# Four graph layers in one kernel: the seam from layer 0 to layer 1 rebuilt, and layer 2 taken by groups of columns

**Profiler page.** How to read it: one execution, slowest core, us unless ns; L and a number is a source line. 1 busy time by engine, 2 the same in 40 slices (tenths; PEclk the granted TensorE clock), 3 DMA queues, 4 the chain that set the end, 5 groups by cost and what they waited for, 6 DMA issues and landing times.

```text
span 993.8 us, 17974 instructions
## 1 busy us (share of the span) xinstructions
PE 888.3 (89%) x6998; PEld 333.9 (34%) x6998; DVE 717.7 (72%) x1158; ACT 542.7 (55%) x941; POOL 536.8 (54%) x662
## 2 busy tenths in 40 slices
PE   6899999999999999999999289999969669999950
PEld 5733222222222222222224222233333234556630
DVE  3555557888788788888874778411669658999977
ACT  2589666666666666666663177001130248888830
POOL 3267659889898988989882100000000017778832
PEclk9979999999999999999999579999959966999995
DMA  8572111121211111021000000000000000000000
GB/s 171 134 140 41 54 58 41 37 70 24 76 37 59 42 47 61 22 78 35 20 18 12 1 1 1 1 1 1 1 1 1 1 0 1 1 1 1 1 1 21
DMA packets 23035, 32.64 MB, mean 33 GB/s; under 512 B 14587, under 2 KB 14715, under 8 KB 21926
## 3 DMA queue, kind: packets, MB, share of 16 engines
q1 hardware_dynamic: 20646, 23.11, 7.8%
q0 software_dynamic: 2304, 8.39, 4.7%
HBM read 38.58 MB, written 1.29 MB: 40 GB/s over the span
## 4 chain that ended last, share of the span: by engine, by line
PE 74%; DVE 19%; issue 4%; ACT 2%; DMA 1%; DVEq 0%; POOL 0%; ACTq 0%
PE ps L1275 23%; PE ps L1285 11%; PE ps L1423 8%; PE ps L1262 6%; DVE big L498 5%; PE ps L1254 4%; PE ps L1371 3%; PE ps L1449 3%; PE ps L1485 3%; PE ps L1131 2%; DVE big L847 2%; DVE big L495 2%; PE ps L1457 1%; PE ps L1242 1%; DVE big L632 1%
## 5 line engine op out<-in xcount | busy, mean ns | idle before, releaser
L632 DVE COPY_PREDICATED big<-mask,ps 128x512 f32<-128x512 uint8 x512 | 341.5, 729 | 113.8 <-PE ps L1262 110.1
L441 POOL TENSOR_SCALAR big<-big 128x512 f32<-128x512 f32 x512 | 355.8, 714 | 74.5 <-PE ps L1285 72.5
L998 ACT ACTIVATE ps<-ps 128x512 f32<-128x512 f32 x512 | 268.6, 583 | 141.8 <-PE ps L1254 141.5
L1275 PE MATMUL ps<-big 128*32 128x512 f32 x2048 | 253.7, 600 | 0.0
L467 POOL TENSOR_TENSOR big<-big 128x512 f32<-128x512 f32 x34 | 56.3, 1657 | 266.3 <-ACT big L1081 266.3
L1285 PE MATMUL ps<-big 128*32 128x512 f32 x1024 | 134.5, 597 | 0.0
L1254 PE MATMUL ps<-op_r,op_l 18*128 18x512 bf16 x512 | 111.7, 384 | 3.9 <-DVE big L632 2.2
L1275 PEld LDWEIGHTS ps<-big 128*32 128x32 f32 x2048 | 53.8, 109 | 119.8 <-issue 110.4
L1485 PE MATMUL ps<-big 66*128 66x512 f32 (+3 forms) x160 | 74.6, 605 | 1.3 <-DVE big L819 1.3
L1262 PE MATMUL ps<-op_r,op_l 9*128 9x512 bf16 x512 | 74.7, 388 | 0.7 <-ACT ps L998 0.5
L498 DVE TENSOR_TENSOR big<-big,mask 128x1024 f32<-128x1024 f32 (+4 forms) x72 | 66.9, 956 | 5.3 <-ACT big L1023 3.8
(11 more groups left out here) (277 smaller groups left out, 1093.3 us busy)
## 6 DMA issues: line engine op xcount, KB each, us to landing
big<-max_scratch SPq DMA_DIRECT2D x8, 1024.0 KB, 4.8
big<-rden_scratch SPq DMA_DIRECT2D x30, 256.0 KB, 3.3
big<-in_adj_dram POOLq DMA_DIRECT2D x12, 512.0 KB, 9.4
op_l<-split_scratch SPq DMA_DIRECT2D x56, 36.0 KB
op_r<-split_scratch SPq DMA_DIRECT2D x56, 36.0 KB
work<-in_adj_dram POOLq DMA_DIRECT2D x2, 512.0 KB, 13.3
h_nat<-in_adj_dram POOLq DMA_DIRECT2D x2, 512.0 KB, 11.8
x_nat<-in_x_dram SPq DMA_DIRECT2D x1, 512.0 KB, 5.1
```

The source lines that it names most:

```text
L441: pool.tensor_scalar(ring[:, k % RING, :], vrow[:, head % 2, i0:i0 + HALF], HUGE, g0[:, head, jt:jt + 1], ALU.min, ALU.max).then_inc(s["ba ...
L632: dve.copy_predicated(ring[:, k % RING, :], mask[:, jt, i0:i0 + HALF], ps[:, slot("tile", k), :])\
L998: act.activation(ps[:, at_slot, :], ps[:, at_slot, :], ACT.Relu, scale=-1.0).then_inc(s["relus"], 1)
L1275: m = pe.matmul(ps[32 * w:32 * (w + 1), MAIN, :], vp[:, head, jt + w // 2, 32 * (w % 2):32 * (w % 2 + 1)], ring[:, (u + w // 2) % RING, :] ...
```

**Starting point.**

| what | value |
|---|---|
| time, median of 3 runs | 990.64 us (990.62 to 991.81) |
| the profiled execution, its own time | 995.63 us |
| its span in the trace | 993.8 us |
| TensorE busy | 888.3 us (89%) |
| VectorE busy | 717.7 us (72%) |
| chain that ended last | PE 74%, DVE 19%, issue 4%, ACT 2%, DMA 1% |
| mean granted TensorE clock | 0.931 |

**Task.**

```python
h = relu(layernorm(x));  x = x + L0(h, adj)     # 8 heads of attention, softmax over 2048 columns
h = relu(layernorm(x));  x = x + L1(h, adj)     # x is (2048, 64), adj (2048, 2048)
h = relu(layernorm(x));  x = x + L2(h, adj)
h = relu(layernorm(x));  x = x + L3(h, adj)

def _layernorm(x, eps=1e-05):
    m = x.mean(-1);  v = x.var(-1)
    return (x - m) / sqrt(v + eps)

def L1(h, adj):                                  # start of layer 1
    h = h - h.mean(-1);  h = h / max(norm(h), 1e-12)
    k = h @ w_k;  q = h @ w_q                    # (2048, 8) each
    scores = k @ q.T / sqrt(8)
    a = adj * softmax(scores);  a = a / a.sum(-1)
    return (a + a@a/2 + (a@a)@(a@a)/12 ...) @ h  # K_TAYLOR = 4, done as repeated products with h

def L2(h, adj):
    Wh = h @ W
    e = leaky_relu((Wh @ a1)[:, None] + (Wh @ a2)[None, :], 0.2)
    return elu(softmax(where(adj > 0, e, -9e15)) @ Wh)
```

**Modification.** At the seam, the two folds that bring the transposed sums back to rows take a centred identity (identity minus 1/64) and one more column that gives the row's mean; `x`'s own mean is taken out in the middle of layer 0. The folds of `accT` are issued ahead of the last aggregations, and the last two blocks are folded one by one, so that row tiles 0 to 11 go ahead of 12 to 15. TensorE turns the raw Relu, not the scaled one; the key and query weights are centred by a matmul, and the root is multiplied into the key and query products. GpSimd subtracts the mean from `h`, scales it, and gives `x` its mean back. In layer 2 the order becomes column half, then row tile, and the first half is turned back within the second. Some scratch moves from `work` to the space of `vrow`.

```diff
# VectorE, before and in the middle of layer 0's loop
-            dve.reduce_sum(fold2[:, D:D + 1], ident[:, 0:P:32], AX.X).then_inc(s["fold_ready"], 1)
+            ts(fold2[:, 0:D], fold2[:, 0:D], -1.0 / D, None, ALU.add)
+            dve.memset(fold2[:, D:DA], 1.0 / D)
+            for w in range(2):
+                ts(cent[:, w * D:(w + 1) * D], ident[0:D, 0:D], -1.0 / D, None, ALU.add)
+            dve.reduce_sum(fold2[:, DA:DX], ident[:, 0:P:32], AX.X).then_inc(s["fold_ready"], 1)
...
                     link(tt(x[:, :, :], x[:, :, :], pb[:, :].unsqueeze(1).to_broadcast([P, NT, D]), ALU.add))
+                    link(dve.reduce_sum(stat[:, 0, :], x[:, :, :], AX.X))
+                    ts(stat[:, 7, :], stat[:, 0, :], 1.0 / D, None, ALU.mult)
+                    link(dve.scalar_tensor_tensor(work[:, :, :], bc(stat[:, 0, :]), -1.0 / D, x[:, :, :], ALU.mult, ALU.add))
# VectorE, after the loop
-            link(tt(x[:, :, :], x[:, :, :], ps[:, 0:2, :].rearrange("p b (t d) -> p (b t) d", d=D), ALU.add))
...
-            dve.scalar_tensor_tensor(work[:, :, :], bc(stat[:, 0, :]), -1.0 / D, x[:, :, :], ALU.mult, ALU.add)\
-                .then_inc(s["centered"], 1)
...
-            tt(work[:, :, :], work[:, :, :], bc(stat[:, 2, :]), ALU.mult).then_inc(s["h_ready"], 1)
+            def add_rows(n):
+                bank, t0 = 4 + n, NT - 2 * TB + n * TB
+                rden = small[:, 48 + n * TB:48 + (n + 1) * TB]
+                dve.wait_ge(s["last_den"], n + 1)
+                link(dve.reciprocal(rden, ps[:, 5 + 2 * n, 0:TB]))
+                dve.wait_ge(s["last_rows"], n + 1)
+                for t in range(t0, t0 + TB):
+                    j = t - t0
+                    r = dve.scalar_tensor_tensor(work[:, t, :], ps[:, bank, j * DA:j * DA + D], rden[:, j:j + 1], work[:, t, :],
+                                                 ALU.mult, ALU.add)
+                link(r)
+                of = GROUPS[n]
+                ts(yr[:, of, :], work[:, of, :], 0.0, None, ALU.max).then_inc(s["relu_ready"], 1)
...
+            link(tt(kq.rearrange("p (u w e) -> p w u e", w=2, e=2 * E),
+                    ps[:, 6:8, 0:KQ // 2].rearrange("p w (u e) -> p w u e", e=2 * E),
+                    stat[:, 2, :].rearrange("p (u w) -> p w u", w=2).unsqueeze(3).to_broadcast([P, 2, NT // 2, 2 * E]), ALU.mult))
# GpSimd
-            pool.tensor_copy(h[:, :, 0:D], work[:, :, :]).then_inc(s["h_copied"], 1)
+            pool.wait_ge(s["means"], 1)
+            pool.tensor_tensor(h[:, :, 0:D], yr, bc(y_mean), ALU.subtract).then_inc(s["h_copied"], 1)
+            pool.wait_ge(s["scaled"], 1)
+            pool.tensor_tensor(h[:, :, 0:D], h[:, :, 0:D], bc(stat[:, 2, :]), ALU.mult).then_inc(s["h_copied"], 1)
...
+            pool.tensor_tensor(x[:, :, :], work[:, :, :], bc(stat[:, 7, :]), ALU.add).then_inc(s["x_back"], 1)
# TensorE, layer 0's end
+            def earlier_heads():
+                pe.wait_ge(s["selected"], TILES0 - 2)
+                pe.wait_ge(s["fold_ready"], 1)
+                pe.wait_ge(s["added"], BY_ROW - BLOCKS)
+                for t in range(NT):
+                    m = pe.matmul(ps[:, t // TB, t % TB * DA:(t % TB + 1) * DA], accT[:, t * P:(t + 1) * P], fold2[:, 0:DA],
+                                  start=True, stop=True)
+                m.then_inc(s["acc_rows"], 1)
...
+                    if u >= UNITS - 3:
+                        u = UNITS - 3 + (u - UNITS + 5) % 3
...
+                if v == VISITS:
+                    earlier_heads()
+                elif v == VISITS + 1:
+                    pe.wait_ge(s["selected"], TILES0)
+                    fold_den(0)
+                    pe.wait_ge(s["w_copied"], 4)
+                    pe.wait_ge(s["wkq_ready"], 1)
+                    fold_rows(0)
+
+            turn_pairs(0)
+            fold_den(1)
+            pe.matmul(ps[0:D, 5, 5 * D:5 * D + 2], w2T[:, :], a12[:, :], start=True, stop=True).then_inc(s["wa_done"], 1)
+            fold_rows(1)
+            turn_pairs(1)
+            for n in range(2):
+                pe.wait_ge(s["hT_ready"], 4 + n)
+                for u in PAIRS[n]:
...
# VectorE, layer 2
-            for jt in range(NT):
-                for b in range(NB):
-                    if jt == 0:
-                        dve.wait_ge(s["vrow2"], 2 * b + 2)
+            for b in range(NB):
+                dve.wait_ge(s["vrow2"], 2 * b + 2)
+                for jt in range(NT):
+                    if b == 1 and jt == 6:
+                        join_halves(0)
+                        join_halves(1)
# TensorE, layer 2
-            for jp in range(NT // 2):
-                for c in range(BLOCKS):
-                    pe.wait_ge(s["gated"], 4 * jp + 2 + c // 2 + 1)
+            for b in range(NB):
+                for jp in range(NT // 2):
+                    pe.wait_ge(s["gated"], b * NT + 2 * jp + 2)
+                    for c in (2 * b, 2 * b + 1):
...
+                    if b == 1 and jp == 4:
+                        turn_out(0)
+            turn_out(1)
```

More of the change, by code:

```diff
@@ L86, in gnn_stack @@
         onesf = sb("onesf", [P, P])
-        fold2 = sb("fold2", [P, D + 1])
+        fold2 = sb("fold2", [P, D + 2])
         stat = sb("stat", [P, 8, NT])
@@ L163, in gnn_stack @@
         eT = big[:, :].rearrange("p (t n) -> p t n", t=NT)
+        spare = [vrow[:, n // 2, n % 2 * TW:(n % 2 + 1) * TW] for n in range(4)]
+        sq1, sq2, yr = [spare[n].rearrange("p (t d) -> p t d", t=NT) for n in range(3)]
+        cent = arel[0:D, :, :, :].rearrange("p r c h -> p (r c h)")
+        GROUPS = slice(0, NT - TB), slice(NT - TB, NT)
+        y_mean, y_prod = small[:, 24:24 + NT], small[:, 8:8 + NT]
         Q_PART, K_PART = (0, 0, 0, 1, 1, 2), (0, 1, 2, 0, 1, 0)
@@ L174, in gnn_stack @@
         KQ = NT * 2 * E
-        kq, kq_rem = wflat[:, 0:KQ], wflat[:, KQ:2 * KQ]
-        kq_part = wflat[:, 2 * KQ:2 * KQ + 3 * KQ // 2].bitcast(BF16).rearrange("p (c n) -> p c n", c=PARTS)
+        kq, kq_rem = spare[3][:, 0:KQ], spare[3][:, KQ:2 * KQ]
+        kq_part = spare[3][:, 2 * KQ:2 * KQ + 3 * KQ // 2].bitcast(BF16).rearrange("p (c n) -> p c n", c=PARTS)
         q_slot = yflat[:, 0:NT * E2 // 2].bitcast(BF16).rearrange("p (t e) -> p t e", t=NT)
@@ L450, in _ @@
                     normalise(k // NT - 2)
-            pool.wait_ge(s["h_ready"], 2)
-            pool.tensor_copy(h[:, :, 0:D], work[:, :, :]).then_inc(s["h_copied"], 1)
+            pool.wait_ge(s["means"], 1)
+            pool.tensor_tensor(h[:, :, 0:D], yr, bc(y_mean), ALU.subtract).then_inc(s["h_copied"], 1)
             pool.memset(k_slot[:, :, ER:P // 2], 0.0)
+            pool.wait_ge(s["h_copied"], 1)
+            pool.wait_ge(s["scaled"], 1)
+            pool.tensor_tensor(h[:, :, 0:D], h[:, :, 0:D], bc(stat[:, 2, :]), ALU.mult).then_inc(s["h_copied"], 1)
             pool.wait_ge(s["kq_parts"], 1)
@@ L664, in _ @@
                     link(tt(x[:, :, :], x[:, :, :], pb[:, :].unsqueeze(1).to_broadcast([P, NT, D]), ALU.add))
+                    link(dve.reduce_sum(stat[:, 0, :], x[:, :, :], AX.X))
+                    ts(stat[:, 7, :], stat[:, 0, :], 1.0 / D, None, ALU.mult)
+                    link(dve.scalar_tensor_tensor(work[:, :, :], bc(stat[:, 0, :]), -1.0 / D, x[:, :, :], ALU.mult, ALU.add))
+            acc = ps[:, 0:4, 0:TB * DA].rearrange("p b (t d) -> p b t d", d=DA)
+            dve.wait_ge(s["acc_rows"], 1)
@@ L666, in _ @@
+            link(tt(work.rearrange("p (b t) d -> p b t d", t=TB), work.rearrange("p (b t) d -> p b t d", t=TB), acc[:, :, :, 0:D],
+                    ALU.add))
+            mean = stat[:, 7, :].rearrange("p (b t) -> p b t", t=TB)
+            link(tt(mean, mean, acc[:, :, :, D], ALU.add))
+            dve.wait_ge(s["cent_done"], 1)
             dve.wait_ge(s["w_turned"], 2)
+            dve.tensor_copy(wkq[:, :], ps[:, 4, D:D + 2 * E]).then_inc(s["wkq_ready"], 1)
             dve.tensor_copy(w2T[:, :], ps[0:D, 4, 0:D]).then_inc(s["w_copied"], 1)
@@ L668, in _ @@
             dve.tensor_copy(w2c[:, 0:D], w2[:, :])
-            dve.wait_ge(s["last_den"], 1)
-            link(dve.reciprocal(small[:, 48:56], ps[:, 3, 0:8]))
-            dve.wait_ge(s["acc_rows"], 1)
-            link(tt(x[:, :, :], x[:, :, :], ps[:, 0:2, :].rearrange("p b (t d) -> p (b t) d", d=D), ALU.add))
-            dve.wait_ge(s["last_rows"], 1)
-            link(tt(work[:, 8:NT, :], ps[:, 2, :].rearrange("p (t d) -> p t d", d=D),
-                    small[:, 48:56].unsqueeze(2).to_broadcast([P, 8, D]), ALU.mult))
@@ L686, in _ @@
[L686 to L691, removed]
-            dve.wait_ge(s["squared"], 2)
-            link(dve.reduce_sum(stat[:, 3, :], y[:, :, :], AX.X))
+            def add_rows(n):
[11 more added lines that the diff above has]
+                ts(yr[:, of, :], work[:, of, :], 0.0, None, ALU.max).then_inc(s["relu_ready"], 1)
+                rows = ps[:, bank, 0:TB * DA].rearrange("p (t d) -> p t d", d=DA)[:, :, D]
+                link(tt(rden, rden, rows, ALU.mult))
```

(190 more changed lines are left out.)

11 lines of the change are left out of this document (2 added, 9 removed).

**After the run.** Run time stayed within half a per cent, down by 0.43%.

The changed kernel took 986.55 us (median of 5 runs, 986.15 to 987.87) where the kernel before took 991.18 us in the same comparison: a ratio of 0.9957, with a 95% interval from 0.9942 to 0.9971. That is 4.3 us faster (2.9 to 5.7), about a third of the 12.5 us that were forecast. The profiled execution took 987.26 us with a span of 985.5 us.

What follows compares the result with a forecast made beforehand. TensorE was taken as the bound at the last aggregations and in layer 2, with serial VectorE passes holding the seam. Terms: -12.0 - 2.5 + 2.0 = -12.5 us, so 978.1 us, 8 in 10 between 973.5 and 983.0.

Steps and rivals of the forecast that it cites:

- its three terms: Whole kernel: 12.0 us gained at the seam, 2.5 us gained in layer 2, 2.0 us lost in mid layer 0.
- The mid-loop passes: Middle of layer 0: VectorE centring x adds about 2.7 us of passes; about 2 us are lost.
- the 1.24 us used: Price of one full-width VectorE pass, read at the seam and used for the added passes in layer 0.
- The seam: From the accT folds to the copy of key and query products: 27.2 us become 15.2, 12.0 us gained.
- the estimate of 10.3 us: Seam: the last Relu comes 10.3 us after 539.00, the start of the accT folds in the kernel before.
- GpSimd's two passes over `h`: Seam: they should end before GpSimd's key copies are wanted; no cost was given.
- Layer 2: Start of layer 2: by column group TensorE can begin about 2.5 us earlier, and stays the bound.
- the 2.49 us of two gates: Layer 2: TensorE waited for both halves of the first gates, beginning at 739.98 after these two gates.
- The half of the final turn: Layer 2: half of the final 1.97 us turn moves inside the loop, where TensorE pays it; no more gained.
- The way to a slower kernel that was named: Folds wait for last normalised blocks, mid-loop passes empty the pipeline, GpSimd's scaling holds the seam: about 994 us; slower: chance 0.04.

**Why the prediction was wrong.**

The forecast was 978.1 us, 12.5 us faster; measured were 986.55 us, 4.3 us faster (2.9 to 5.7). The direction was right and its three terms had the right sign. All three were mis-sized, the cost in the middle of layer 0 the most.

**Main cause.** The change gains about 9.5 us at the seam between layers 0 and 1, and gives more than half of it back in the middle of layer 0, where VectorE's three full-width passes over `x` stand as one block (the kernel before has the first of them alone). With these passes at three places 18 and 32 tiles apart, the kernel took 981.29 us, and its ratio to the kernel before fell from 0.9957 to 0.9867; in the traces the two added passes then cost 0.8 us in place of 5.5. The kernel before with only the two added passes became 5.9 us slower.

- **The mid-loop passes were put at 2 us lost, as 2.7 us of added passes less some slack.** They lost 5.6 us from tile 256 to tile 273 (21.63 us against 16.00). The forecast priced VectorE's time and took TensorE's wait for the whole loss. The stall is 3.0 us of it: the step from one select to the next grew from 2.33 to 5.35 us, by the whole of the added passes (the centring alone took 1.64 us in place of the 1.24 us used), and no slack took anything off, since the add to `x` ahead of them makes TensorE wait 0.2 us in the kernel before. The other 2.6 us came behind the stall, when the granted clock fell to 0.50 for 6.8 us; this split is read from the traces, as no run had the stall without the lower clock. The failed step was to let a stall of the bounding engine cost only its length.
- **The seam was put at 12.0 us gained, as 27.2 us becoming 15.2.** It gained 9.5 us (27.14 us from the last select to the turn of the query parts, against 36.65). The order of events was as forecast: the last Relu ended 0.4 us later than the estimate of 10.3 us, the products were ready in time. Nearly all of the missing 2.5 us comes from one step, that GpSimd's two passes over `h` would not matter if they ended before GpSimd's key copies were wanted. They did end before, and meanwhile held two VectorE instructions on the path: a scalar instruction ahead of the product of root, keys and queries for 0.9 us, and a cast behind it, where the forecast had taken the path as unchanged, for 1.5 us longer than with GpSimd idle. Moving the passes behind the key copies brought both back and the query parts forward by 2.3 us, but then held an instruction of one element for 1.1 us more.
- The Trainium skill has this in "SBUF — State Buffer", section "Who interferes with whom": VectorE and GpSimd share one pair of ports as an exclusive lock; casts and scalar instructions in a 2-port mode contend for it, and whoever issues first holds it for the whole instruction; a VectorE instruction with two inputs in SBUF contends with a GpSimd instruction that reads SBUF. By that rule the trace agrees: the cast and the scalar instruction ended 0.15 and 0.17 us behind the GpSimd pass that ran, and the 1x1 product of two SBUF operands, after the move, within 0.01 us of it.
- **Layer 2 was put at 2.5 us gained by an earlier start.** TensorE did begin 2.4 us earlier behind the first gate (2.6 us after it in place of 5.0). That this is close to the forecast is luck: the forecast took it for the 2.49 us of two gates, and these two gates still stand ahead of the first product. What went is the stretch from the start of the first gate to that of the second (734.98 to 737.35 us): a gate, and VectorE's wait for ScalarE's row of the second column half. From the first gate of layer 2 to the first product of layer 3 every kernel with the new order took 75.02 to 75.06 us, against 75.63 before, and 76.11 in the kernel before with the two added passes: 0.6 to 1.1 us. The failed step was to take the earlier start as time saved whole, with nothing for the clock.
- **What layer 2 lost lies in the clock.** TensorE begins the layer at the lower clock in either order. From its first product to layer 3 it worked 6.5 us at the lower clock in the kernel before (7.5 in the one with the added passes), and 9.2 us in all four kernels with the new order. In the changed kernel the surplus lies in the turns ahead of layer 3 (8.13 us in place of 6.72, 5.5 us of them at the lower clock in place of 2.7); in the three others most of it lies at the start of the layer, where the first 32 matmul records took 6.54 to 6.57 us in place of 5.52. An estimate at full clock, with half of that time taken off, is 72.4 us for both kernels of the old order and 70.4 us for all four of the new: the order is worth 2.0 us, and the extra 2.7 us at the lower clock take 1.4 us of it back. Why the clock rose where it did stays open.
- **The half of the final turn, put at no gain because it moves into the loop,** came out so: 1.7 us more in the loop, 1.4 us less behind it. (The whole turn was 3.1 us; the 1.97 us that the forecast halved is the part of the denominators alone.)
- **The way to a slower kernel that was named** had three conditions. Folds ahead of the last aggregations waiting for normalised blocks did not come about; the folds ran in 3.71 us, as long as before. The other two came in part: the mid-loop passes did empty TensorE's queue, and GpSimd's passes did hold the seam. Both were seen as a danger, and the sum gave the first only 2 us and the second nothing.

Put together, the measured terms are -9.5 - 0.6 + 5.6 = -4.5 us. That the loss in layer 0 and the gain at the seam add up was tested by taking the loss away: with the passes apart the kernel took 981.29 us. Layer 2's 0.6 us was read from traces only; no run undid that part alone, and runs could hardly resolve it.

**What to carry to other kernels.**

Work that is put into the slack of a loop should come in pieces, not as a block: here passes of 1.2 to 1.7 us, one at a time, made TensorE wait at most some tenths, and three of them, 4.7 us at once, cost 5.6 us. Where a side engine shares something with the one on the path, ask not only whether it ends in time but what runs on the other engine meanwhile; the smallest instruction can be the one that is held. And price the start of a stage at the clock that it will have, not at that of its middle: here the same 32 matmul records took 5.4 to 6.6 us at the start of a layer and 3.43 us within it.

**What the runs showed of the hardware.**

A stall of TensorE of 2.85 to 2.87 us within a stage at full clock came with 6.8 us at the 1.2 GHz level (a granted clock of 0.50), in all three kernels with the block of passes: from 309.4, 308.1 and 308.7 us, where TensorE resumed at 309.4, 308.9 and 309.2. None of the kernels without the block had a half clock between tile 16 and the last tile of layer 0. Waits of 0.2 to 0.6 us did not bring it.

A VectorE instruction of a single element took 1.23 us in place of 0.15 while GpSimd ran a pass of 1.90 us, one of 128x16 took 1.07 in place of 0.18, and a cast of 128x256 took 1.82 in place of 0.29. Reductions were not held: one over 128x256 elements and one over 128x32 ran beside GpSimd's late passes at 0.42 and 0.19 us, and at 0.42 and 0.18 us in the kernel before.
